# Border between two stages of an adapter FFN on one Trainium2 core: ffn weights split in two parts, block 1 prepared ahead, another start

## The chip, the cores and the metric

One core of one Trainium2 chip runs the whole program. The metric is the device time of one execution in microseconds; before the change three executions gave 289.32, 289.92 and 293.99, median 289.92.

## The reference

1,024 tokens (32 sequences of 32) of width 512 go through a gated FFN of inner width 1,376 whose three projections carry LoRA adapters (rank 16), chosen per sequence, then through a second dense layer with masks, and are added to x:

```python
def lora_add(base, inp, A, B):           # Ab, Bb: the sequence's own adapter
    t = jnp.einsum('bri,bni->bnr', Ab, inp)
    return base + jnp.einsum('bor,bnr->bno', Bb, t) * SCALE
...
gate = lora_add(jnp.einsum('bnh,fh->bnf', x, W_gate), x, A_gate, B_gate)
up = lora_add(jnp.einsum('bnh,fh->bnf', x, W_up), x, A_up, B_up)
act = jax.nn.silu(gate) * up
down = lora_add(jnp.einsum('bnf,hf->bnh', act, W_down), act, A_down, B_down)
...
dots = jax.nn.softmax(down @ centroids.T / TEMPERATURE, axis=-1)
hits = dots > THRESHOLD
query_sel, cluster_sel = jnp.any(hits, axis=1), jnp.any(hits, axis=0)
dense = down @ weight.T + bias
out = x + jnp.where(query_sel[:, None] & cluster_sel[assignments][None, :], dense, 0)
```

## The kernel before

**Stage 1, gate and up (to about 166 us).** Tokens go in 8 blocks of 128, two at a time (4 pairs), and the inner width in three thirds `j` of 512, 512 and 352. For each pair and third PE runs `project` for gate and up with both blocks `u` (L825), adds the LoRA part (`add_lora`, L842), ACT takes the silu, DVE multiplies (`times_up`), PE transposes the result (L802) and ACT copies it to `act_T`. All gate and up weights are loaded once and stay split in `w_split`; their raw copies are staged in `act_T`.

**Its first pair** is written out by hand: while the weights of the first third (8 pieces of 256 KB, `load_w0`) arrive, ACT and DVE split them piece by piece and PE follows. Ahead of that PE runs `WARM_UPS` = 32 small matmuls on a tile of ones, which POOL fills as its fourth instruction. `adapters_in` (L810) multiplies x by the adapters of both blocks, `a_raw`, whose 8 loads (`load_adapter`: read an index into a register, then one 64 KB DMA, L235 and L236) are issued by SP (6) and ACT (2). DVE then forms `t_split` (L608 to L614), which must come before the first `add_lora`. In DVE's order the low half of the first gathered b (`split_b_lo`, from POOL's first gather, L353) stands ahead of that.

**Stage 2, down and dense (from about 166.5 us).** For each block n: `down` over 11 chunks in three groups (`D_GROUPS`; L915), signalled by `d_group`, with operands `at_part` that ACT and DVE split from `act_T` group by group (`at_group_hi`, `at_group_lo`; semaphores `at_hi`, `at_lo`); the LoRA of the block before (`td_chain` on DVE, L680 to L684, then L922 and L930); its transposition (L937); and its dense product with the ffn weights (`dense`, L943). PE's `step(n)` starts with waits on `ad_lo` (the block's down-adapter, split) and on `at_lo` for its first group. The group operands have one buffer each: group k of block n+1 is split after `d_group` says that PE has done group k of block n.

**The border.** The ffn weights (4 chunks of 2×288 columns) are split into `ffn_split`, which lies where the weights of the third `j` = 2 were, so ACT waits for the last `up_done` of stage 1 and then does all of it in one instruction (L534; DVE's half L743). Behind it on ACT stand the load of the Exp table (L536), the adapter `ad_part_hi(1)`, `bd_part_hi(0)` and the three groups of block 1; behind it on DVE stand `onehot` (L747), `ad_part_lo(1)`, `bd_part_lo(0)` and the same three groups.

**The end.** DVE evacuates the dense product adding the bias (L694, L698), POOL adds x (`add_x`, L360, after `dense_out` of the block), and a masked copy (L791) waits for `mask_ready` and POOL's `y_done`. The last block's softmax decision (`decide`, L724 to L726) comes ahead of the last count of hits on PE (L956), which the row mask (L1037) and all masked copies need.

Of the kernel before, what the change touches and what calls it, by code (L numbers as in the profile page):

```python
# [27 lines left out]
ALU = mybir.AluOpType  # L28
# [27 lines left out]
WARM_UPS = 32  # L56
# [6 lines left out]
def build(nc, xT, x_tok, idx, idx_rows, wgu, wdT, ffnT, a_gu, a_dn, b_gu, b_dn, bias, assign, out):  # L63
# [41 lines left out]
    ffn_split = w_split[:, W_OFF[2]:W_OFF[2] + HC * 4 * HALF].rearrange("p (c s n) -> p c s n", c=HC, s=2)  # L105
    assert FC * 2 * DN_ROW <= W_OFF[2] and HC * 4 * HALF <= HC * 4 * WIDTH[2]
# [54 lines left out]
    dense_done, dense_out, logits_out, y_done = (sem(n) for n in ("dense_done", "dense_out", "logits_out", "y_done"))  # L161
    last_logits = sem("last_logits")
    down_half = sem("down_half")
# [70 lines left out]
    def load_adapter(queue, u, n, b):  # L234
        l = queue.value_load(idx_sb[0:1, bass.ds(n * BPB + b, 1)], min_val=0, max_val=LORAS - 1)  # L235
        queue.dma_start(a_raw[:, u, b, :, :].rearrange("p c r -> p (c r)"),  # L236
                        a_gu[bass.ds(l, 1), :, :].rearrange("l p n -> (l p) n")).then_inc(ld_a[u], 16)
# [9 lines left out]
    def _(sp):  # L247
# [3 lines left out]
        def load_a(i, u, n, batches=range(BPB)):  # L251
            sp.wait_ge(ld_idx, 16)
            for b in batches:
                load_adapter(sp, u, n, b)
# [14 lines left out]
        load_w0(sp, 0, 1)  # L269
        sp.dma_start(idx_sb[0:1, :], idx.rearrange("(a n) -> a n", a=1)).then_inc(ld_idx, 16)  # L270
# [3 lines left out]
        for c in range(2):  # L274
            load_w0(sp, 1, c)
        load_a(0, 0, 0)
        load_a(0, 1, 1, batches=range(BPB - 2))
# [50 lines left out]
    def _(pool):  # L328
        pool.iota(lane[:, :], pattern=[[0, 1]], base=0, channel_multiplier=1).then_inc(rows_step, 1)
        pool.memset(ident[:, :], 0.0).then_inc(consts, 1)  # L330
        pool.memset(own_batch[:, :, :, :], LORA_SCALE).then_inc(consts, 1)
        pool.memset(ones[:, :], 1.0).then_inc(consts, 1)
        pool.wait_ge(consts, 3)
# [5 lines left out]
        pool.wait_ge(consts, 5)  # L339
# [740 lines left out]
```

## Time and profile before

| | us |
|---|---|
| three executions | 289.32, 289.92, 293.99 (median 289.92) |
| the profiled execution | 289.34 |
| its span, first to last instruction | 287.3 |
| PE busy with matmuls | 271.7 (95%) |
| DVE, ACT, POOL busy | 122.3, 105.8, 33.5 |

The profiled execution's time is 2.0 us above its span; launch and end lie around the span. A busy share is an average: PE at 95% leaves some 15 us, and where they lie is what the rows below are about. In a row of the timeline the number in brackets is how long the engine had been idle, and for what it waited by the profile.

### The profile page before, as it was taken

The numbers are of one execution on the slowest core, as the hardware profiler recorded it, in microseconds if no ns is written. First come the engines' busy times: TensorE is split into PE (matmuls) and PEld (weight loads), VectorE is DVE, ScalarE is ACT, GpSimd is POOL, SyncE is SP. The second block draws the span as 40 slices with busy tenths as digits, with TensorE's granted clock in tenths as the row PEclk, the third lists the DMA queues.
The fourth block names the chain that finished last, engine by engine and source line by source line (L and its number), as shares of the span: only waits on it lengthen the run. The fifth ranks groups of instructions, "written<-read, shape, count | busy, mean of one in ns | idle before, by whom it ended". The sixth has DMA issues, their size and how long they took to land.

```text
span 287.3 us, 4911 instructions
## 1 busy us (share of the span) xinstructions
PE 271.7 (95%) x1733; PEld 244.0 (85%) x1733; DVE 122.3 (43%) x223; ACT 105.8 (37%) x203; POOL 33.5 (12%) x39
## 2 busy tenths in 40 slices
PE   6998999999999999999999995999999999999980
PEld 5786888878798878888787994999999999999970
DVE  2748523202124030242172736353637365554676
ACT  5529335122223130352262729152432515141334
POOL 2111020100021000201000100203022130303011
PEclk9999999999999999999999999799999999999997
DMA  6889403231041257032005203304131221202007
GB/s 233 288 303 320 133 10 140 69 94 36 0 144 55 83 193 263 14 132 88 13 0 201 87 18 88 113 13 123 37 90 49 74 74 49 73 0 74 2 0 292
DMA packets 22511, 29.21 MB, mean 102 GB/s; under 512 B 2242, under 2 KB 14530, under 8 KB 22498
## 3 DMA queue, kind: packets, MB, share of 16 engines
q1 hardware_dynamic: 19282, 20.39, 22.1%
q0 software_dynamic: 2112, 7.73, 8.5%
q10 hardware_dynamic: 1104, 0.92, 1.0%
q8 instruction: 7, 0.11, 0.1%
q14 instruction: 6, 0.05, 0.0%
HBM read 26.94 MB, written 2.10 MB: 101 GB/s over the span
## 4 chain that ended last, share of the span: by engine, by line
PE 89%; DVE 3%; ACT 3%; issue 2%; DMA 1%; ACTq 0%; DVEq 0%; SPq 0%
PE bank L825 41%; PE bank L915 24%; PE bank L943 8%; PE bank L842 5%; PE bank L802 3%; PE bank L810 2%; DMA act_T<-wgu 1%; PE bank L930 1%; ACT w_split L229 1%; DVE w_split L232 1%; ACT bank L569 1%; PE bank L937 1%; PE bank L819 1%; DVE wd_raw L726 0%; PE bank L1020 0%
## 5 line engine op out<-in xcount | busy, mean ns | idle before, releaser
L825 PE MATMUL bank<-w_split,x_split 128*128 128x512 f32 (+1 forms) x576 | 129.8, 378 | 1.0 <-ACT w_split L229 1.0
L825 PEld LDWEIGHTS bank<-w_split,x_split 128*128 128x128 f32 x576 | 102.5, 190 | 19.3 <-issue 4.8
L915 PE MATMUL bank<-w_split,b_split 128*128 128x288 f32 (+1 forms) x336 | 49.4, 299 | 0.0
L915 PEld LDWEIGHTS bank<-w_split,b_split 128*128 128x128 f32 (+1 forms) x336 | 45.2, 189 | 0.0
L626 DVE TENSOR_TENSOR act_stage<-act_stage,bank 128x512 f32<-128x512 f32 (+1 forms) x24 | 14.1, 628 | 65.6 <-PE bank L842 53.2
L915 PE MATMUL bank<-w_split,at_first 128*128 128x288 f32 x192 | 28.5, 307 | 3.7 <-DVE at_first L232 3.7
L415 ACT ACTIVATE act_T<-bank 128x512 f32<-128x512 f32 (+5 forms) x32 | 13.9, 461 | 46.8 <-PE bank L802 46.8
L915 PEld LDWEIGHTS bank<-w_split,at_first 128*128 128x128 f32 x192 | 27.3, 199 | 4.1 <-DVE at_first L232 3.9
L409 ACT ACTIVATE act_stage<-bank 128x512 f32<-128x512 f32 (+1 forms) x24 | 12.0, 550 | 41.4 <-PE bank L842 41.4
L353 POOL DMA_INDIRECT b_raw<-b_gu,pair_rows x12 | 12.0, 1001 | 116.0 <-DVE b_split L232 98.7
L943 PE MATMUL bank<-w_split,b_split 128*128 128x288 f32 x168 | 24.2, 297 | 0.0
L943 PEld LDWEIGHTS bank<-w_split,b_split 128*128 128x128 f32 x168 | 22.8, 188 | 0.0
L360 POOL TENSOR_TENSOR act_T<-act_T 128x512 f32<-128x512 f32 x8 | 10.3, 1286 | 83.9 <-DVE act_T L698 73.4
L232 DVE TENSOR_TENSOR b_split<-act_T,b_split 128x512 fp32r<-128x512 f32 (+2 forms) x24 | 10.4, 464 | 21.9 <-ACT b_split L229 21.6
L842 PE MATMUL bank<-b_split,t_T 64*128 64x512 f32 (+1 forms) x144 | 18.2, 385 | 0.7 <-ACT t_T L404 0.7
L487 ACT ACTIVATE t_T<-bank 128x128 fp32r<-128x128 f32 x8 | 2.2, 277 | 42.4 <-PE bank L922 42.4
L842 PEld LDWEIGHTS bank<-b_split,t_T 64*128 64x128 f32 x144 | 12.2, 185 | 5.7 <-issue 3.4
L232 DVE TENSOR_TENSOR x_split<-x_raw,x_split 128x512 fp32r<-128x512 f32 x8 | 5.5, 692 | 23.1 <-ACT x_split L229 23.1
L368 POOL DMA_INDIRECT b_raw<-b_dn,b_rows x8 | 9.2, 1156 | 48.4 <-DVE b_split L232 28.4
L232 DVE TENSOR_TENSOR b_split<-b_raw,b_split 128x1024 fp32r<-128x1024 f32 (+1 forms) x12 | 13.3, 1111 | 3.1 <-ACT b_split L229 3.1
L232 DVE TENSOR_TENSOR w_split<-act_T,w_split 128x512 fp32r<-128x512 f32 (+2 forms) x16 | 13.3, 872 | 2.5 <-ACT w_split L229 2.5
L802 PE MATMUL bank<-ident,act_stage 128*128 128x128 f32 (+1 forms) x88 | 13.6, 273 | 0.5 <-DVE act_stage L626 0.5
(84 smaller groups left out, 227.8 us busy)
## 6 DMA issues: line engine op xcount, KB each, us to landing
act_T<-wgu SPq DMA_DIRECT2D x4, 512.0 KB, 5.8
wd_raw<-wdT SPq DMA_DIRECT2D x2, 1024.0 KB, 7.0
act_T<-x_tok SPq DMA_DIRECT2D x8, 256.0 KB, 2.6
out<-act_T SPq DMA_DIRECT2D x8, 256.0 KB, 2.2
a_raw<-a_gu SPq DMA_DIRECT2D x30, 64.0 KB, 1.8
x_raw<-xT SPq DMA_DIRECT2D x7, 256.0 KB, 2.7
act_T<-wgu SPq DMA_DIRECT2D x6, 256.0 KB, 4.8
act_T<-wgu SPq DMA_DIRECT2D x4, 352.0 KB, 6.5
```

The costliest lines, as they stand in the source:

```text
L232: return eng.tensor_tensor(dst, src, hi.bitcast(F32), ALU.subtract)
L353: pool.indirect_dma_start(out=b_raw[:, B_HOME[j], 0:2 * WIDTH[j]], out_offset=None, in_=b_gu[j], in_offset=bass.IndirectOffsetOnAxis(ap=pa ...
L360: pool.tensor_tensor(act_T[:, m, 0:H], act_T[:, m, 0:H], act_T[:, m, H:2 * H], ALU.add).then_inc(y_done, 1)
L368: pool.indirect_dma_start(out=bd_raw, out_offset=None, in_=b_dn, in_offset=bass.IndirectOffsetOnAxis(ap=b_rows[:, n:n + 1], axis=0)).then_ ...
L409: act.activation(act_stage[:, u, 0:WIDTH[j]], acc(j, 0, u), ACT.Silu).then_inc(silu_done, 1)
L415: last = act.activation(act_T[0:rws, 2 * i + u, k0 * P:(k0 + kn) * P], bank[7][0:rws, o:o + kn * P], ACT.Copy)
L626: dve.tensor_tensor(stage, stage, acc(j, 1, u), ALU.mult).then_inc(act_done, 1)
L802: last = pe.transpose(bank[7][0:w, k * P:(k + 1) * P], act_stage[:, u, k * P:k * P + w], ident[:, :])
L825: last = pe.matmul(acc(j, gu, u), x_part(u, xs, c), w_part(j, c, ws, gu), start=(c == 0 and (xs, ws) == (0, 0)), stop=False)
L842: last = pe.matmul(acc(j, gu, u), t_T[own, gu, ts, :], b_split[own, v, bs, gu * w:(gu + 1) * w], start=False, stop=(bs == 1))
L915: last = pe.matmul(bank[2 * q + half][:, 0:HALF], at_part(as_, k, k + 1)[0:r, :], wd_split[0:r, k, ws, wd_cols(q, half)], start=(k == 0 an ...
L943: last = pe.matmul(bank[4 + half][:, 0:cols], stationary[:, ds_, c * P:(c + 1) * P], ffn_split[:, c, ws, half * HALF:half * HALF + cols], ...
```

## The change

- **ffn weights.** `ffn_split` moves down by two chunks, so that its first two chunks lie in the area of the weights of `j` = 1, which is free one step of stage 1 earlier, and its last two in that of `j` = 2. The split is done in two parts: part 0 on ACT and DVE at the end of the last pair, behind the first two groups of block 0; part 1 right behind the last `silu` and `times_up`. `dense` waits for both.
- **The border's order.** `ad_part(1)` and `bd_part(0)` move up behind part 1, ahead of the last copies of stage 1 on ACT. Group 0 of block 1 is split on ACT right behind those copies, ahead of the Exp table; `onehot` on DVE goes behind the three groups.
- **The start.** `ones` is filled as POOL's second instruction and has a semaphore of its own; 42 warm-ups instead of 32. Block 1's x is loaded by SP behind the first two weight pieces (it was ACT's first instruction); the last two weight pieces are issued by SP (they were ACT's); block 1's four adapters are loaded by POOL (they were SP's and ACT's), behind POOL's constants and ahead of its first gather. PE takes the second weight chunk for block 0 before it turns to block 1; ACT and DVE split in that order.
- **Bias and x.** POOL sums bias + x into `act_T` as soon as block m's activations are no longer needed (`bias_and_x`), and DVE's evacuation adds this sum; POOL's add behind the evacuation is gone, and the masked copy waits for DVE's own semaphores.

```diff
-WARM_UPS = 32
+WARM_UPS = 42
-    ffn_split = w_split[:, W_OFF[2]:W_OFF[2] + HC * 4 * HALF].rearrange("p (c s n) -> p c s n", c=HC, s=2)
+    ffn_at = W_OFF[2] - HC // 2 * 4 * HALF
+    ffn_split = w_split[:, ffn_at:ffn_at + HC * 4 * HALF].rearrange("p (c s n) -> p c s n", c=HC, s=2)
...
@@ SP
         load_w0(sp, 0, 1)
+        load_x(0, 1, 1)
         sp.dma_start(idx_sb[0:1, :], idx.rearrange("(a n) -> a n", a=1)).then_inc(ld_idx, 16)
...
-        for c in range(2):
+        for c in range(HC):
             load_w0(sp, 1, c)
         load_a(0, 0, 0)
-        load_a(0, 1, 1, batches=range(BPB - 2))
...
@@ POOL
         pool.iota(lane[:, :], pattern=[[0, 1]], base=0, channel_multiplier=1).then_inc(rows_step, 1)
+        pool.memset(ones[:, :], 1.0).then_inc(ones_ready, 1)
         pool.memset(ident[:, :], 0.0).then_inc(consts, 1)
         pool.memset(own_batch[:, :, :, :], LORA_SCALE).then_inc(consts, 1)
-        pool.memset(ones[:, :], 1.0).then_inc(consts, 1)
...
+        pool.wait_ge(ld_idx, 16)
+        for b in range(BPB):
+            load_adapter(pool, 1, 1, b, ld_a_first)
         pool.wait_ge(rows_ready, 2)
...
-        def add_x(m):
-            pool.wait_ge(dense_out, m + 1)
+        def bias_and_x(m):
+            pool.wait_ge(at_lo, 3 * m + 3)
             pool.wait_ge(ld_xres, 16 * m + 16)
-            pool.tensor_tensor(act_T[:, m, 0:H], act_T[:, m, 0:H], act_T[:, m, H:2 * H], ALU.add).then_inc(y_done, 1)
+            pool.tensor_tensor(act_T[:, m, 0:H], bias_rep, act_T[:, m, H:2 * H], ALU.add).then_inc(xb_ready, 1)
...
-            if n >= 1:
-                add_x(n - 1)
-        add_x(BLOCKS - 1)
+            if n == 0:
+                pool.wait_ge(ld_bias, 16)
+            bias_and_x(n)
...
@@ ACT, first steps
             split_x_hi(0, 0, first=True)
-            split_w_hi(0, 0, 1)
+            split_w_hi(0, 0, 2)
             split_x_hi(0, 1, first=True)
-            split_w_hi(0, 1, 2)
-            load_w0(act, 1, 2)
-            split_w_hi(0, 2, 3)
-            load_w0(act, 1, 3)
-            split_w_hi(0, 3, HC)
-            act.wait_ge(ld_idx, 16)
-            load_adapter(act, 1, 1, BPB - 2)
-            split_w_hi(0, HC, HC + 1)
-            load_adapter(act, 1, 1, BPB - 1)
-            split_w_hi(0, HC + 1, 2 * HC)
+            split_w_hi(0, 2, 2 * HC)
...
@@ ACT, last pair and border
                     at_group_hi(0, 1)
+                    ffn_part_hi(0)
...
+        def ffn_part_hi(part):
+            act.wait_ge(ld_ffn, 16)
+            cs = slice(2 * part, 2 * part + 2)
+            split_hi(act, ffn_split[:, cs, 0, :], ffn_raw[:, cs, :]).then_inc(ffn_hi, 1)
...
-        act.dma_start(x_raw[:, 1, :, :], xT.rearrange("(c p) t -> p c t", p=P)[:, :, P:2 * P]).then_inc(ld_x[1], 16)
...
         silu(PAIRS - 1, THIRDS - 1, STEPS)
+        act.wait_ge(up_done, STEPS)
+        ffn_part_hi(1)
+        ad_part_hi(1, 1, 1)
+        bd_part_hi(0, 0)
         copy_actT(PAIRS - 1, THIRDS - 1, 0, STEPS)
         at_group_hi(0, 2)
         copy_actT(PAIRS - 1, THIRDS - 1, 1, STEPS)
-        act.wait_ge(up_done, STEPS)
-        act.wait_ge(ld_ffn, 16)
-        split_hi(act, ffn_split[:, :, 0, :], ffn_raw).then_inc(ffn_hi, 1)
-        act.wait_ge(consts, 6)
+        act.wait_ge(d_group, 1)
+        at_group_hi(1, 0)
         act.activation(warm[:, :], ident[:, 0:1], ACT.Exp)
-        ad_part_hi(1, 1, 1)
-        bd_part_hi(0, 0)
-
-        for k in range(3):
+        for k in range(1, 3):
             act.wait_ge(d_group, k + 1)
             at_group_hi(1, k)
...
@@ DVE (first steps in the order of ACT's; ffn_part_lo(0) behind at_group_lo(0, 1))
+        def ffn_part_lo(part):
+            dve.wait_ge(ffn_hi, part + 1)
+            cs = slice(2 * part, 2 * part + 2)
+            split_lo(dve, ffn_split[:, cs, 1, :], ffn_raw[:, cs, :], ffn_split[:, cs, 0, :]).then_inc(ffn_lo, 1)
...
-            dve.tensor_tensor(act_T[:, m, 0:HALF], bank[4][:, 0:HALF], bias_rep[:, 0:HALF], ALU.add).then_inc(dense_out, 1)
+            dve.tensor_tensor(act_T[:, m, 0:HALF], act_T[:, m, 0:HALF], bank[4][:, 0:HALF], ALU.add).then_inc(dense_out, 1)
...
         times_up(THIRDS - 1, STEPS)
+        ffn_part_lo(1)
+        ad_part_lo(1, 1)
+        bd_part_lo(0, 0)
         at_group_lo(0, 2)
-        dve.wait_ge(ffn_hi, 1)
-        split_lo(dve, ffn_split[:, :, 1, :], ffn_raw, ffn_split[:, :, 0, :]).then_inc(ffn_lo, 1)
-        dve.wait_ge(ld_bias, 16)
+        for k in range(3):
+            at_group_lo(1, k)
...
         dve.tensor_scalar(onehot, assign_rep, lane_f[0:CLUSTERS, :], None, ALU.is_equal).then_inc(onehot_ready, 1)
-        ad_part_lo(1, 1)
-        bd_part_lo(0, 0)
-        for k in range(3):
-            at_group_lo(1, k)
...
-            dve.wait_ge(y_done, k + 1)
+            dve.wait_ge(y_half, k + 1)
+            dve.wait_ge(dense_out, k + 1)
...
@@ PE
-            pe.wait_ge(consts, 3)
+            pe.wait_ge(ones_ready, 1)
...
+            pe.wait_ge(w_lo, 2)
+            chunk(0, 0, 0, 1)
             pe.wait_ge(x_lo, 2)
-            chunk(0, 0, 1, 0)
+            for c in range(2):
+                chunk(0, 0, 1, c)
...
-            pe.wait_ge(ffn_lo, 1)
+            pe.wait_ge(ffn_lo, 2)
```

## Rows read from the trace of the kernel before

**Rows 1.** Chain in order of time: start us, us, what

```profile
179.82 4.97 PE bank L915 x24
...
194.56 3.18 PE bank L915 x24
```

**Rows 2.** Stretches: us, busy us of each engine (instructions), PEclk, DMA share, GB/s

```profile
6.18:10.03 3.85, 3.85 (x9) 2.89 (x10) 3.61 (x8) 2.90 (x5) 0.05 (x1) 1.00 1.03 356
176.17:179.82 3.65, 0.00 (x0) 0.00 (x1) 3.65 (x6) 2.87 (x7) 0.38 (x1) 1.00 0.20 52
180.70:184.11 3.41, 3.41 (x17) 3.41 (x16) 0.76 (x5) 0.00 (x0) 1.02 (x1) 0.50 0.47 156
```

**Rows 3.** Timeline, PE at the border: start us, us, what [idle before <-releaser]

```profile
169.78 0.49 PE L802 MATMUL bank<-ident,act_stage 128*128 128x128 f32 x3
...
171.94 4.23 PE L915 MATMUL bank<-w_split,b_split 128*128 128x288 f32 x30
```

**Rows 4.** Timeline, ACT at the border

```profile
164.18 0.62 ACT L229 ACTIVATE b_split<-act_T 128x512 fp32r<-128x512 f32 x1
...
166.12 0.82 ACT L409 ACTIVATE act_stage<-bank 128x352 f32<-128x352 f32 x2 [1.31 <-PE bank L842]
...
170.31 0.54 ACT L415 ACTIVATE act_T<-bank 128x256 f32<-128x256 f32 x2 [3.37 <-PE bank L802]
...
172.65 2.13 ACT L229 ACTIVATE w_split<-wd_raw 128x2304 fp32r<-128x2304 f32 x1
...
174.80 1.28 ACT L536 ACT_TABLE_LOAD   x1
...
176.21 0.77 ACT L229 ACTIVATE w_split<-b_raw 128x704 fp32r<-128x704 f32 x1
```

**Rows 5.** Timeline, DVE at the border

```profile
166.68 0.95 DVE L626 TENSOR_TENSOR act_stage<-act_stage,bank 128x352 f32<-128x352 f32 x2 [0.79 <-ACT act_stage L409]
...
171.38 0.62 DVE L232 TENSOR_TENSOR b_split<-act_T,b_split 128x256 fp32r<-128x256 f32 x2 [3.75 <-ACT b_split L229]
...
174.82 2.56 DVE L232 TENSOR_TENSOR w_split<-wd_raw,w_split 128x2304 fp32r<-128x2304 f32 x1 [2.81 <-ACT w_split L229]
...
177.29 0.47 DVE L747 TENSOR_SCALAR wd_raw<-wd_raw,lane_f 64x512 bf16<-64x512 int32 x1
...
177.69 0.88 DVE L232 TENSOR_TENSOR w_split<-b_raw,w_split 128x704 fp32r<-128x704 f32 x1
...
179.09 0.68 DVE L232 TENSOR_TENSOR at_first<-act_T,at_first 128x512 fp32r<-128x512 f32 x1
```

**Rows 6.** Timeline of the first 32 us, four engines

```profile
1.60 3.59 PE L849 MATMUL bank<-ones 128*128 128x128 bf16 x32 [1.60 <-POOL ones L332]
...
4.04 0.91 SPq L241 DMA_DIRECT2D act_T<-wgu  x2
...
6.18 11.61 PE L825 MATMUL bank<-w_split,x_split 128*128 128x512 f32 x42 [0.99 <-ACT w_split L229]
...
6.70 5.91 SPq L236 DMA_DIRECT2D a_raw<-a_gu  x6
...
15.55 1.22 DVE L232 TENSOR_TENSOR b_split<-b_raw,b_split 128x1024 fp32r<-128x1024 f32 x1 [2.46 <-ACT b_split L229]
...
19.61 0.49 DVE L608 TENSOR_TENSOR t_masked<-bank,own_batch 128x128 f32<-128x128 f32 x2 [2.84 <-PE bank L810]
```

**Rows 7.** Line 353, all its gathers: duration ns min/median/max, first and last start

```profile
L353 POOL DMA_INDIRECT b_raw<-b_gu,pair_rows x12: 932/940/1498, 10.0 to 130.0; - x12
```

**Rows 8.** Timeline, POOL at the border

```profile
179.44 2.29 POOL L368 DMA_INDIRECT b_raw<-b_dn,b_rows  x1 [19.09 <-DVE x_split L232]
```

**Rows 9.** Line 726, all its instructions: duration ns min/median/max

```profile
L726 DVE SCALAR_TENSOR_TENSOR wd_raw<-row_sum,wd_raw x3: 225/559/1275, 266.3 to 275.9; 128x64 bf16<-128x64 f32 x2, 128x384 bf16<-128x384 f32 x1
```

**Rows 10.** Timeline, the end

```profile
275.79 1.27 POOL L360 TENSOR_TENSOR act_T<-act_T 128x512 f32<-128x512 f32 x1 [13.46 <-DVE act_T L698]
...
277.20 0.24 PE L956 MATMUL bank<-ones,wd_raw 128*64 128x128 bf16 x1 [0.70 <-DVE wd_raw L726]
```

More of the change, by code:

```diff
@@ L104, in build @@
     wd_split = w_split[:, 0:FC * 2 * DN_ROW].rearrange("p (k s n) -> p k s n", k=FC, s=2)
-    ffn_split = w_split[:, W_OFF[2]:W_OFF[2] + HC * 4 * HALF].rearrange("p (c s n) -> p c s n", c=HC, s=2)
-    assert FC * 2 * DN_ROW <= W_OFF[2] and HC * 4 * HALF <= HC * 4 * WIDTH[2]
+    ffn_at = W_OFF[2] - HC // 2 * 4 * HALF
+    ffn_split = w_split[:, ffn_at:ffn_at + HC * 4 * HALF].rearrange("p (c s n) -> p c s n", c=HC, s=2)
+    assert FC * 2 * DN_ROW <= ffn_at
     b_flat = b_split[:, :, :, :].rearrange("p u s n -> p (u s n)")
@@ L160, in build @@
     bd_done, down_copied, downT_done, dnT_hi, dnT_lo = (sem(n) for n in ("bd_done", "down_copied", "downT_done", "dnT_hi", "dnT_lo"))
-    dense_done, dense_out, logits_out, y_done = (sem(n) for n in ("dense_done", "dense_out", "logits_out", "y_done"))
+    dense_done, dense_out, logits_out, xb_ready = (sem(n) for n in ("dense_done", "dense_out", "logits_out", "xb_ready"))
     last_logits = sem("last_logits")
+    y_half = sem("y_half")
+    ones_ready = sem("ones_ready")
+    ld_a_first = sem("ld_a_first")
     down_half = sem("down_half")
@@ L232, in split_lo, with load_adapter @@
         return eng.tensor_tensor(dst, src, hi.bitcast(F32), ALU.subtract)
-    def load_adapter(queue, u, n, b):
+    def load_adapter(queue, u, n, b, loaded):
         l = queue.value_load(idx_sb[0:1, bass.ds(n * BPB + b, 1)], min_val=0, max_val=LORAS - 1)
         queue.dma_start(a_raw[:, u, b, :, :].rearrange("p c r -> p (c r)"),
-                        a_gu[bass.ds(l, 1), :, :].rearrange("l p n -> (l p) n")).then_inc(ld_a[u], 16)
+                        a_gu[bass.ds(l, 1), :, :].rearrange("l p n -> (l p) n")).then_inc(loaded, 16)
     def load_w0(queue, gu, c):
@@ L661, in pair @@
                     at_group_lo(0, 1)
+                    ffn_part_lo(0)
         def at_group_lo(n, q):
@@ L693, in evacuate_first @@
                 dve.tensor_copy(logits[:, bass.ds(m, 1), :].rearrange("p a c -> p (a c)"), bank[5][:, H - HALF:HALF]).then_inc(logits_out, 1)
-            dve.tensor_tensor(act_T[:, m, HALF:H], bank[5][:, 0:H - HALF], bias_rep[:, HALF:H], ALU.add)
+            dve.wait_ge(xb_ready, m + 1)
+            dve.tensor_tensor(act_T[:, m, HALF:H], act_T[:, m, HALF:H], bank[5][:, 0:H - HALF], ALU.add).then_inc(y_half, 1)
         def evacuate_second(m):
             dve.wait_ge(dense_done, 2 * m + 2)
-            dve.tensor_tensor(act_T[:, m, 0:HALF], bank[4][:, 0:HALF], bias_rep[:, 0:HALF], ALU.add).then_inc(dense_out, 1)
+            dve.tensor_tensor(act_T[:, m, 0:HALF], act_T[:, m, 0:HALF], bank[4][:, 0:HALF], ALU.add).then_inc(dense_out, 1)
         def step(n, q):
@@ L807, in adapters_in @@
                 pe.wait_ge(ld_x[v], 16 * i + 16)
-                pe.wait_ge(ld_a[v], 16 * BPB * (i + 1))
+                if v == 0:
+                    pe.wait_ge(ld_a[0], 16 * BPB * (i + 1))
+                elif isinstance(i, int) and i == 0:
+                    pe.wait_ge(ld_a_first, 16 * BPB)
+                else:
+                    pe.wait_ge(ld_a[1], 16 * BPB * i)
                 for c in range(HC):
@@ L858, in first_step @@
             chunk(0, 0, 0, 0, products=((0, 1),))
+            pe.wait_ge(w_lo, 2)
+            chunk(0, 0, 0, 1)
             pe.wait_ge(x_lo, 2)
-            chunk(0, 0, 1, 0)
+            for c in range(2):
+                chunk(0, 0, 1, c)
             for gu in range(2):
-                for c in range(HC):
-                    if gu == c == 0:
-                        continue
+                for c in range(0 if gu else 2, HC):
                     if gu and c == HC - 1:
```

16 lines of the change are left out of this document (8 added, 8 removed).

## The prediction

> **What bounds the kernel now.** I read the chain of waits first: PE works through nearly all of it (it is busy 95% of the span), so what can be won lies where PE stands still or runs slowly. The stretches show three such places. The other 33 take (11.61 - 3.85) / 33 = 0.24 each. The third is the end, where PE waits 0.70 us for a small DVE instruction [rows 10]. Elsewhere the chain is PE back to back; no edit there can gain.
>
> **The border.** PE ends block 0 at 171.94 + 4.23 = 176.17 [rows 3] and waits for the low half of block 1's first group, which DVE starts at 179.09 and ends at 179.77 [rows 5]. What stands ahead of it: on ACT the ffn split (2.13 from 172.65), the Exp table (1.28), the adapter (0.77) and bd [rows 4]; on DVE, fed by these, the ffn low half (2.56), onehot (0.47), the adapter (0.88) and bd [rows 5]. I follow both queues in the new order.
>
> ACT is idle 1.31 us before the silu at 166.12 and 3.37 before the copy at 170.31 [rows 4]. Part 0 (half of 2.13, so 1.07) begins when the split at 164.18 ends (164.80) and is done at 165.87: hidden. Part 1 begins behind the silu, at 166.94; with the adapter (0.77) and bd (128x512, priced as the split at 164.18: 0.62) it ends at 169.4, again before 170.31: hidden. The copies at 172.2 end at 172.77 as before; group 0 of block 1 then takes 0.62, to 173.4. Its own wait, for PE's first group of block 0, is long met: those products end with the transposition at 169.78 [rows 3].
>
> DVE ends its group splits about 165.9 and does part 0 in 1.28, to 167.2. That moves `times_up` from 166.68 [rows 5] by 0.5; PE's transposition of its result comes only at 169.78 [rows 3] and `times_up` ends at 168.15, so 1.6 is left. Part 1 (1.28), adapter (0.88) and bd (0.68) end at 171.0, before the split at 171.38, ahead of which DVE had been idle 3.75 [rows 5]. Group 0 of block 1 is ready on DVE at 173.4 + 0.7 = 174.1, while PE asks for it at 176.17. So the wait goes with 2.1 us to spare, PE never idles, and the slow stretch goes too. Worth: 3.65 + (4.97 - 3.18) = **5.4 us**.
>
> What is late next: the td chain of block 0. Its input is there at 176.17; ACT and DVE must first split the third group of block 1, which waits for the same signal (0.6 each, as the split at 171.38), then onehot (0.47) and three instructions on 64 columns (0.225 each by the shortest of [rows 9], an estimate): about 178.6. PE wants it 24 products on, at 176.17 + 3.18 = 179.35. Some 0.7 us is left; a POOL add in the way (1.27 [rows 10]) would cost at most 0.6.
>
> **Bias and x.** In the end DVE's decision for the last block (L726) takes 1.275 us; its shortest, on the same 64 columns, 0.225 [rows 9]. It starts with POOL's add of x, 275.79 to 277.06 [rows 10], and ends with it. The add no longer stands there. DVE gets 1.05 us back; PE's wait, as the profile models its ends, is 0.70 [rows 10]. The row mask and the eight masked copies follow directly on that count, so the end moves by 0.70 to 1.05: I take **0.9**. The adds go into the steps, one per step as before; each waits for a group split and a load of x that both come a whole step before the evacuation that reads the sum, and no gather waits for it longer than that load. DVE's evacuations read the sum where they read the bias: same cost.
>
> **The start.** Ten more warm-ups at 3.59 / 32 = 0.11 are 1.1 us; starting about 0.4 earlier (two POOL fills no longer ahead, an estimate) they end near 5.9, where the first product was at 6.18 [rows 6]. So PE starts 0.3 us earlier and without the 0.99 us gap. If the clock then rises by the time the first products run, the nine cost 9 x 0.24 instead of 3.85: 1.7 us. Best case 2.0; worst, nothing.
>
> The queues: SP gains one load of x and two of weights (0.45 each by the row at 4.04) and loses two adapter loads (1.1 each by the row at 6.70), so the second third's weights go out about 0.9 earlier. ACT loses five DMAs and two index reads, so its splits come no later. POOL is the one that pays: four adapter loads now stand ahead of the first gather, which began at 10.0 [rows 7]. No row shows a plain load on POOL. Below: 1.1 each as on SP. Above: SP's 1.1 with its 0.3 of issue (an estimate) replaced by the longest gather, 2.29 [rows 8], so 3.1. The nearest row is the median gather, 0.94 [rows 7], and it gives 1.1 to 1.7, by whether POOL reads the next index meanwhile; I take 1.5. The index arrives near 5.7 (SP's first adapter DMA, 6.70, less one such period). So the gather begins at 10.1, **11.7** or 18.1. DVE's low half of the gathered b ended at 16.77 and DVE then waited 2.84 us for PE's adapter products [rows 6]. A gather 1.7 late therefore leaves 1.1 us of that, which caps the start's gain at 1.1, as `t_split` and the first LoRA products cannot come earlier. I take **1.0**; ends: +2.0, and 8.1 - 2.84 = 5.3 lost.
>
> Sum: 289.34 (the profiled execution, 2.0 over its span) - 5.4 - 0.9 - 1.0 = **282.0 us**. That execution lies beside two of the three shown, 289.32 and 289.92; against their median of 289.92 the forecast is 2.7% less. The bound of what can be told from no change is 2%, here 284.1.
>
> **Rivals.**
> (a) *POOL's loads are starved.* While they are issued DVE subtracts almost without pause (3.61 of 3.85 us [rows 2]), and a gather beside such work took 2.29 where the median is 0.94 [rows 7, 8]. At 3.1 per load the start loses 5.3. PE would then idle for that long and come back at half clock, another 1.8 (the price at the border): 289.34 - 5.4 - 0.9 + 5.3 + 1.8 = 290.1, slower than before; from 2.9 us per load on it decides the sign. Against it: of the twelve gathers of the first stage the median took 0.94 and the longest 1.50 [rows 7], and the 2.29 stands alone. 6%. [...] No run here shows a plain load on POOL yet.
> (b) *The clock does not rise earlier,* or the gather comes 2.8 late: the start gives nothing, 283.0, and with a little lost up to 284.5. For it: PE was busy 3.59 us with warm-ups and the clock stayed low for another 3.85 of products; how far the gap of 0.99 caused that, the trace can't say. 15%. [...]
> (c) *A new wait at the border:* the td chain or group 1 of block 1, behind the Exp table, comes late. 0.6 to 1.5 us: 282.6 to 283.5; if PE still stands 2 us or more there, 284 to 286. Against it the 2.1 and 0.7 us above. 13%.
> (d) *The change doesn't do what it says:* some part of the ffn split isn't hidden, for instance because its raw copy lands late. Then ACT's queue ends where it ended and 5.4 stays: 287.4. That load was issued in the stage before. 2%.
> (e) *The whole start is won* (loads at 1.1 and an early rise): 289.34 - 5.4 - 1.05 - 2.0 = 280.9, and 280.0 with earlier data. 14%.
> The forecast itself, 281.2 to 283.0: 50%.
>
> **How the numbers follow.** The forecast, (e), (b) and the near part of (c) lie between 280.0 and 285.3, some 88%; outside are (a), (d), the far part of (c) and what I haven't thought of. Faster by over 2% (under 284.1) are the forecast, (e), most of (b) and of (c): 0.81. Within 2%: (a), (d), the rest, 0.17. Slower by over 2%, above 295.7, needs (a) at more than twice its price: 0.02.
>
> **What would show it.** Border: PE busy through 172 to 180 with granted clock 1.00, and the ffn split as two instructions on ACT inside its two idle stretches. Wrong, if PE has a wait at L915 or L922 there. End: L726 at 0.23 for the last block and no POOL add beside it. Start: the first 512-column product near 5.9; products at 0.23 apart before 10 us; POOL's first gather near 11.7; DVE's t_masked (L608) near 18.5 instead of 19.61. The forecast is wrong above all if the gather begins later than 13, or if PE stops at the border.

## The result and the profile after

The changed kernel takes 288.71 us (median of 20 runs, 287.50 to 289.83) against 290.48 for the kernel before in the runs beside it: ratio 0.9937, 95% interval 0.9915 to 0.9959. That is a gain of 0.6%, no difference by the 2% bound, and outside the forecast range of 280.0 to 285.3. The profiled execution took 288.59 us with a span of 286.9; before it was 289.34 and 287.3. So the two profiles differ by 0.4 us of span, where 7.3 were forecast. Some executions of a kernel are in a slower state, and as medians here are of all its runs but ratios of its fast runs alone, a quotient of two medians can differ a little from the ratio given.

**The border went as forecast.** The chain of waits of the changed kernel (start us, us, what) has PE back to back, with the 30 products of block 0 and the 24 of block 1 in one piece:

```profile
178.08 7.18 PE bank L929 x54
```

The 24 now take 3.36 in PE's timeline, with no idle time ahead, and PE finds the td chain's result ready for its transposition (no wait in brackets at L936):

```profile
177.83 4.23 PE L929 MATMUL bank<-w_split,b_split 128*128 128x288 f32 x30
181.90 3.36 PE L929 MATMUL bank<-w_split,at_first 128*128 128x288 f32 x24
185.10 0.27 PE L936 MATMUL bank<-ident,t_split 128*128 128x128 f32 x1
```

The stretches that answer to [rows 2] (us, busy us of each engine with instructions, PEclk, DMA share, GB/s) have the clock at 1.00 where it was 0.50:

```profile
178.08:182.30 4.22, 4.22 (x34) 4.22 (x33) 1.74 (x2) 3.28 (x7) 1.45 (x2) 1.00 0.39 105
182.30:185.30 3.00, 3.00 (x25) 3.00 (x24) 1.80 (x7) 0.41 (x2) 1.07 (x1) 1.00 0.48 117
```

On ACT the split of the ffn weights is two instructions ahead of the copies that answer to [rows 4]:

```profile
170.59 1.16 ACT L233 ACTIVATE w_split<-wd_raw 128x1152 fp32r<-128x1152 f32 x1
...
172.72 1.17 ACT L233 ACTIVATE w_split<-wd_raw 128x1152 fp32r<-128x1152 f32 x1
```

and on DVE, as in [rows 5], block 1's first group is ready at 179.21 + 0.69 = 179.90. PE asks for it at 181.90: 2.0 us to spare, where 2.1 were forecast.

```profile
179.21 0.69 DVE L236 TENSOR_TENSOR at_first<-act_T,at_first 128x512 fp32r<-128x512 f32 x1 [1.31 <-ACT at_first L233]
...
184.16 0.23 DVE L692 TENSOR_TENSOR t_split<-t_masked,t_split 128x64 f32<-128x64 f32 x1
```

**The end went as forecast too.** DVE's decision for the last block has lost POOL's add beside it: 0.23 us for 1.27, and PE's products behind it have no wait where [rows 10] had 0.70:

```profile
276.34 0.23 DVE L735 SCALAR_TENSOR_TENSOR wd_raw<-row_sum,wd_raw 128x64 bf16<-128x64 f32 x1
...
276.72 0.30 PE L970 MATMUL bank<-ones,wd_raw 128*64 128x128 bf16 x2
```

**The start lost what the two had won.** The chain of the changed kernel runs, in its first 32 us, through POOL's loads and then through the gather:

```profile
10.68 0.51 issue
11.19 0.53 POOL a_raw L240
11.73 0.30 issue
12.03 9.31 DMA b_raw<-b_gu,pair_rows
21.37 1.06 ACT b_split L233
22.53 1.23 DVE b_split L236
23.75 0.41 DVE t_masked L610 x2
...
25.09 1.10 PE bank L832 x4
26.21 0.61 ACT t_T L411
26.86 2.93 PE bank L855 x12
```

The gather is issued at 12.03, close to the forecast 11.7, but lands 9.31 us later; before, it landed 4.4 us after its issue at 9.98 (POOL's timeline of before, and the view of that one gather):

```profile
9.98 1.11 POOL L353 DMA_INDIRECT b_raw<-b_gu,pair_rows  x1 [7.06 <-DVE b_rows L586]
```

```profile
DMA to landing us min/median/max: 4.4/4.4/4.4
```

`t_masked` stands at 23.67 for 19.61 [rows 6]: 4.1 us late. PE waits 4.61 us, and its clock falls:

```profile
25.09:31.40 6.31, 5.62 (x20) 3.92 (x21) 4.60 (x5) 5.19 (x7) 0.00 (x0) 0.50 0.89 310
```

From the transposes of t to the next step's first transposition (25.09 to 33.35) PE now needs 8.26 us; before it was 6.40 (21.11 to 27.51). Sum of the loss: (25.09 - 21.11) + (8.26 - 6.40) = 5.8 us, and the second pair's adapter products begin at 57.04 where they began at 51.14: 5.9. So the account closes: -5.4 - 0.9 + 5.9 = -0.4 of span (5.4 and 0.9 are the forecast's terms; the first run below measures them).

POOL's timeline shows its four loads 1.14 to 1.19 us apart, SP's (the row with SPq) that the second third's 2 MB of weights begin at 11.41, ahead of the gather (the eight are these four and the four of the next third, which begin at 21.18):

```profile
7.71 0.73 POOL L240 DMA_DIRECT2D a_raw<-a_gu  x1 [4.67 <-issue]
...
12.03 1.24 POOL L360 DMA_INDIRECT b_raw<-b_gu,pair_rows  x1 [0.30 <-issue]
```

```profile
11.41 11.53 SPq L268 DMA_DIRECT2D act_T<-wgu  x8
```

Before, the same weights began at 12.65, behind the gather:

```profile
12.65 9.98 SPq L264 DMA_DIRECT2D act_T<-wgu  x8
```

The DMA queues of that stretch, 13.0 to 16.5 us (packets, MB, share of the 16 engines; q1 is SP's queue with the weights, q0 POOL's with the gather):

```profile
q1 hardware_dynamic: 344, 1.22, 93.6%
q0 software_dynamic: 8, 0.01, 2.2%
```

and from 16.5 to 21.4:

```profile
q1 hardware_dynamic: 240, 0.84, 42.5%
q0 software_dynamic: 144, 0.52, 26.1%
```

The 8 packets can't be the gather's own. In the trace of before, where POOL's queue holds nothing but this gather, it is 144 packets of 0.52 MB (queues from 10.0 to 14.4 us):

```profile
q0 software_dynamic: 144, 0.52, 38.6%
```

Here all 144 fall behind 16.5, so the 8 are left from POOL's adapter loads. For 3.5 us the gather moves nothing; then its 0.52 MB share the engines with what is left of the weights.

**Theory 1**: the gather is late because the weights are in the DMA queues ahead of it. **Rival 1**: it is late because POOL's own queue holds the four adapter loads ahead of it. A third view, that the border's gain was given back later in the kernel, is tested by the first run.

### The profile page after: what moved, and what is told of

Its sections match the earlier page's. It is cut to its first block, busy times and chain, and to the rows that moved or that the text cites. A ratio compares the mean times of both kernels' runs of the same rounds, so it can differ in the third digit from the quotient of the medians.

```text
span 286.9 us, 4934 instructions
## 1 busy us (share of the span) xinstructions
PE 271.1 (94%) x1743; PEld 243.3 (85%) x1743; DVE 116.7 (41%) x224; ACT 106.1 (37%) x204; POOL 34.9 (12%) x43
## 4 chain that ended last, share of the span: by engine, by line
PE 88%; DMA 4%; ACT 2%; issue 1%; DVE 1%; POOLq 1%; SPq 1%; POOL 0%; ACTq 0%; DVEq 0%
PE bank L838 39%; PE bank L929 24%; PE bank L957 8%; PE bank L855 7%; PE bank L810 3%; DMA b_raw<-b_gu,pair_rows 3%; PE bank L823 2%; PE bank L944 1%; DMA idx_sb<-idx 1%; PE bank L951 1%; ACT bank L571 1%; PE bank L832 1%; POOLq L239 1%; PE bank L1034 0%; DVE b_split L236 0%
## 5 line engine op out<-in xcount | busy, mean ns | idle before, releaser
L628 DVE TENSOR_TENSOR act_stage<-act_stage,bank 128x512 f32<-128x512 f32 (+1 forms) x24 | 14.1, 628 | 66.0 <-PE bank L855 54.4
L929 PE MATMUL bank<-w_split,at_first 128*128 128x288 f32 x192 | 26.9, 296 | 0.0
L929 PEld LDWEIGHTS bank<-w_split,at_first 128*128 128x128 f32 x192 | 25.8, 188 | 0.2 <-issue 0.2
L855 PE MATMUL bank<-b_split,t_T 64*128 64x512 f32 (+1 forms) x144 | 19.5, 405 | 0.7 <-ACT t_T L411 0.7
L236 DVE TENSOR_TENSOR b_split<-act_T,b_split 128x512 fp32r<-128x512 f32 (+2 forms) x24 | 11.3, 500 | 19.7 <-ACT b_split L233 19.2
L855 PEld LDWEIGHTS bank<-b_split,t_T 64*128 64x128 f32 x144 | 13.0, 196 | 6.1 <-issue 3.4
L375 POOL DMA_INDIRECT b_raw<-b_dn,b_rows x8 | 8.6, 1074 | 69.8 <-DVE x_split L236 41.2
L233 ACT ACTIVATE b_split<-b_raw 128x1024 fp32r<-128x1024 f32 (+1 forms) x12 | 11.7, 973 | 8.4 <-DMA b_raw<-b_gu,pair_rows 8.4
L367 POOL TENSOR_TENSOR act_T<-wd_raw,act_T 128x512 f32<-128x512 f32 x8 | 10.3, 1286 | 36.7 <-DMA act_T<-x_tok 36.7
```

The costliest lines, as they stand in the source:

```text
L233: return eng.activation(dst, src, ACT.Copy)
L236: return eng.tensor_tensor(dst, src, hi.bitcast(F32), ALU.subtract)
L367: pool.tensor_tensor(act_T[:, m, 0:H], bias_rep, act_T[:, m, H:2 * H], ALU.add).then_inc(xb_ready, 1)
L628: dve.tensor_tensor(stage, stage, acc(j, 1, u), ALU.mult).then_inc(act_done, 1)
L855: last = pe.matmul(acc(j, gu, u), t_T[own, gu, ts, :], b_split[own, v, bs, gu * w:(gu + 1) * w], start=False, stop=(bs == 1))
L929: last = pe.matmul(bank[2 * q + half][:, 0:HALF], at_part(as_, k, k + 1)[0:r, :], wd_split[0:r, k, ws, wd_cols(q, half)], start=(k == 0 an ...
```

## The experiments

Twelve kernels ran. Times are medians; ratios are to the kernel before, run beside them (289.9, 290.0, 289.9 and 290.9 us in the four groups). Line numbers shift by a few from kernel to kernel.

**Old start, new border and end.** All hunks of the change but those of the first loads, first steps and warm-ups.

> The changed kernel with the first loads, the first steps and the warm-ups of the kernel before; border, and bias + x summed ahead, as changed. If the start alone lost what the border and the end gained, the time is the 290.5 us of before less 5.4 (3.65 of gap and 1.79 of low clock) and less 0.9: 284.2 us, 0.978 of before; the gather of block 0's adapters lands about 4.4 us after its issue, and the first pair ends as early as before. If instead the border's gain is given back later in the kernel, it stays at 287 to 289 us.

Measured: 283.48 us, 0.9766 (0.9716 to 0.9816). Span 281.2 against 287.3, second pair's adapter products 51.33 against 51.14: 6.3 us won behind the start, as 5.4 + 0.9. Nothing is given back later. The two terms can be told apart by a DVE instruction between the border and the last block's decision, in the timelines of before and of this run:

```profile
271.60 0.21 DVE L715 TENSOR_REDUCE row_max<-wd_raw 128x1 f32<-128x64 f32 x1
```

```profile
266.36 0.21 DVE L731 TENSOR_REDUCE row_max<-wd_raw 128x1 f32<-128x64 f32 x1
```

It stands 5.24 us earlier, 5.4 with the 0.2 that this run's first pair was late; the span ends 6.1 earlier, so 0.9 is won behind it.

**New start alone**, on the kernel before.

> The kernel before with the changed start alone (loads, first steps, warm-ups); border and end as before. If the start alone costs: the second pair's adapter products stood at 57.20 us in the changed kernel and at 51.30 before, so 290.5 + 5.9 = 296.4 us, 1.020 of before. If the loss belongs to how the start and the border act together, 290 to 292 us.

Measured: 295.48 us, 1.0183 (1.0126 to 1.0239). The start alone costs 1.8%, and the two parts add up: 0.9766 x 1.0183 = 0.9945, the change has 0.9937.

**The weights behind the gather**, in the changed kernel.

```diff
+        sp.wait_ge(ld_b[0], 16)
         for c in range(HC):
             load_w(1, c)
```

> The changed kernel, but SP waits for the first gather to land before it issues the 2 MB of the next weight block. Theory 1 (these weights, issued 0.6 us ahead of the gather, fill the DMA engines): the gather lands 4 to 5 us after its issue at about 12.0 us in place of 9.3, the t chain on VectorE starts at 18.5 to 19.5 us in place of 23.7, and the time falls by 3 to 5 us to 284 to 286 us, unless the weights, now issued at about 16.5, are awaited. Rival 1 (the gather is late because the four adapter loads stand ahead of it in POOL's own queue): it still takes 8 us or more, the weights start after it at 20 us or later, and the time is 290 us or above.

Measured: 288.89 us, 0.9957 (0.9923 to 0.9991). The mechanism came out as theory 1 has it, the time as neither. With POOL's four loads still ahead of it, the gather was issued at 12.07 and landed 4.3 us later, as this view of the line and POOL's and ACT's timelines show:

```profile
DMA to landing us min/median/max: 4.3/4.3/4.3
```

```profile
12.07 1.32 POOL L361 DMA_INDIRECT b_raw<-b_gu,pair_rows  x1 [0.31 <-issue]
```

```profile
16.44 1.06 ACT L233 ACTIVATE b_split<-b_raw 128x1024 fp32r<-128x1024 f32 x1 [3.91 <-DMA b_raw<-b_gu,pair_rows]
...
33.15 1.06 ACT L233 ACTIVATE b_split<-b_raw 128x1024 fp32r<-128x1024 f32 x1 [5.41 <-DMA b_raw<-b_gu,pair_rows]
```

Rival 1 falls: POOL's loads alone do not make the gather late. `t_masked` began at 19.23, before its old 19.61, with a gather issued 2.09 us later than before. The same run shows when a gather moves if nothing is beside it. From 13.2 to 14.1 us the DMA engines carry nothing at all, and from 14.1 to 16.4 they carry the gather:

```profile
DMA packets 0, 0.00 MB, mean 0 GB/s; under 512 B 0, under 2 KB 0, under 8 KB 0
```

```profile
q0 software_dynamic: 144, 0.52, 66.3%
```

So its first packet comes about 2.0 us after the issue, with nothing on the engines for the last 0.9 of them, and about 4.5 in the changed kernel, where all 144 lie behind 16.5. Of the 4.9 us that the gather lost, some 2.5 lie ahead of its first packet and the rest in sharing the engines.

Two things ate the gain. The weights, now issued at 16.43, were late, and PE waited 0.35 and 1.48 us (0.49 at the second place before). And one gather later the same happened again: the second was issued at 24.68 beside the third third's weights (from 24.44), took 8.4 us, and PE stood for it and came back at the low pace:

```profile
28.68 0.66 PE L811 MATMUL bank<-ident,act_stage 128*128 128x128 f32 x4 [1.48 <-DVE act_stage L629]
...
36.19 1.08 PE L811 MATMUL bank<-ident,act_stage 128*128 128x128 f32 x4 [4.11 <-ACT act_T L423]
36.93 5.34 PE L839 MATMUL bank<-w_split,x_split 128*128 128x512 f32 x12
```

So the same wait, on the next gather.

**Block 1's adapters on SP**, in the changed kernel; none on POOL, so the weights go out at 16.1 us.

```diff
         load_a(0, 0, 0)
+        for b in range(BPB):
+            load_adapter(sp, 1, 1, b, ld_a_first)
...
-        for b in range(BPB):
-            load_adapter(pool, 1, 1, b, ld_a_first)
```

> The changed kernel with the four adapter loads of block 1 issued by SP behind those of block 0, none by POOL. The gather is then issued at about 10.5 us and the weights at 14 to 16 us. Theory 1 and rival 1 both give a gather that lands at about 15 us (4.4 after its issue), a t chain from 18 to 19 us and 283.5 to 285.5 us. If the gather takes 8 us or more here, neither is the cause, and it is the order of the other first loads that slows it.

Measured: 286.31 us, 0.9875 (0.9836 to 0.9914), just above the range. The gather landed 5.0 us after 10.62 and `t_masked` began at 19.12; what is missing is the second gather again, for which PE waits 1.47 us ahead of 31.85.

**POOL's loads behind the gather**, in the changed kernel, one profile.

```diff
                 in_offset=...).then_inc(ld_b[j], 16)
+            if g == 0:
+                for b in range(BPB):
+                    load_adapter(pool, 1, 1, b, ld_a_first)
```

> The changed kernel with POOL's four adapter loads behind the first gather in its queue, the 2 MB of weights still issued by SP at about 11.4 us. The gather is then issued at about 10.5 us, 0.9 ahead of the weights. Theory 1: what counts is whether the gather's packets are in the DMA queues before the weights'; a lead of 0.9 us gives a landing between the 4.4 us of before (lead 2.7) and the 9.3 of the changed kernel (lead -0.6), and the nearer to 4.4 the sooner the gather's packets get out. Rival 1 (POOL's own queue): nothing stands ahead of the gather, so 4.4 us. The adapters land late in either case, so the time itself (285 to 291 us) tells nothing.

Measured: 285.65 us, once. The gather was issued at 10.36, 1.6 us ahead of the weights (SP was later than expected, at 11.96), and landed after 5.0:

```profile
DMA to landing us min/median/max: 5.0/5.0/5.0
```

A lead of 1.6 us was enough here, although the 2 MB then run beside the gather. By itself this run doesn't part the two theories.

**The weights first**, in the old-start kernel, one profile: no plain load on POOL, but the weights ahead of all adapter loads.

```diff
+        for c in range(HC):
+            load_w(1, c)
         load_a(0, 0, 0)
         load_a(0, 1, 1, batches=range(BPB - 2))
-        for c in range(HC):
-            load_w(1, c)
```

> The run with the old start (283.5 us) with one order turned round: SP issues the 2 MB of the next weight block ahead of the adapter loads of blocks 0 and 1. POOL does nothing but the gather, issued at about 9.5 us; the weights go out at about 7.5 to 9.5 us. Theory 1: the gather takes 7 us or more from issue to landing in place of 4.4, though no adapter load is in POOL's queue; the t chain starts at 21 us or later and the time rises by 1.5 to 5 us to 285 to 288.5 us. Rival 1 (POOL's adapter loads make the gather late): 4 to 5 us, and only the adapters' own later issue (2 us) shows: 284 to 285 us.

Measured: 285.81 us, once. The weights began at 5.01, the gather at 9.84, and it took 7.8:

```profile
DMA to landing us min/median/max: 7.8/7.8/7.8
```

`t_masked` began at 22.41. Here the adapters were late as well (PE waited 2.09 us for them, then did its adapter products to 22.4), so the time can't be put down to the gather; its landing can. With the run that held the weights back, this shows theory 1 from both sides: POOL's loads without the weights leave 4.3 us, the weights without POOL's loads make 7.8. Whether POOL's loads add something once the weights are there (9.3 to 10.0 us in the three kernels with both) these runs do not separate.

**Early warm-ups** (the tile of ones written first, 42 warm-ups) in the old-start kernel, and then also **the changed order of the first splits and products**.

> The old-start run (283.5 us) with the constant of the warm-ups written first and 42 warm-ups in place of 32, all loads where they were. Expected of the early rise of the clock: TensorE's first 42 products, which took 11.9 us with the old warm-ups and 10.5 in the changed kernel, shrink by 0.3 to 1.4 us, and the pair's end with them: 282.2 to 283.2 us, ratio to before 0.973 to 0.976. Rival: those products wait for the weights' splits, not for the clock, and the time stays at 283.5 us.

> The run with the early warm-ups, and also the changed order of the first splits and products (weight pieces 0 and 1 split together ahead of block 1's x, the product of piece 1 for block 0 ahead of block 1's). The rest of the start is that of before: block 1's x on ACT's own queue, the adapters on SP and ACT. Expected: the first products have one idle stretch less, 0.1 to 0.5 us off, so 282 to 283 us; rival: x of block 1 comes later than pieces 0 and 1 need it, and block 1's products wait: 0 to 0.5 us more.

Measured: 283.10 us, 0.9747 (0.9717 to 0.9778), and 284.89, 0.9795 (0.9754 to 0.9835). The first can't be told from the old-start run. In the profile of the second the first products are faster (`t_masked` at 19.17 against 19.85 with the old start), and yet the time is above the 282 to 283 us expected: ACT's and PE's timelines show the second gather again, issued at 21.36, 0.25 us behind the first of the third third's weights.

```profile
29.43 1.06 ACT L233 ACTIVATE b_split<-b_raw 128x1024 fp32r<-128x1024 f32 x1 [3.76 <-DMA b_raw<-b_gu,pair_rows]
```

```profile
32.48 0.63 PE L816 MATMUL bank<-ident,act_stage 128*128 128x128 f32 x4 [2.07 <-ACT act_T L419]
```

**The second gather earlier**, in that kernel, in two ways: released by the first piece of the second third's weights in place of the third, or right behind the first gather.

```diff
             if g == 1:
-                pool.wait_ge(ld_w[1][HC - 2], 16)
+                pool.wait_ge(ld_w[1][0], 16)
```

> The run with early warm-ups and the changed order of the first products (284.9 us), in which the second gather, issued at 21.4 us beside the 1.4 MB of the weights for the third step (21.1 to 22.4), landed 8.1 us later and TensorE stood 2.07 us before 32.48. Here POOL issues this gather when the first piece of the second weight block has landed, 2 to 3 us ahead of the third step's weights. If a gather is late because of weights ahead of it in the queues, it now lands before 26.5 us and the 2.07 us go: 282 to 283 us, 0.973 of before, below the run with early warm-ups alone. If it is late because any large transfer runs beside it (the second block's last pieces do), it lands at 27 us or later and 1 us or less is won: 284 to 285.

> The same kernel with the second gather right behind the first in POOL's queue, at about 12 us, ahead of the second weight block (SP issues it from 12.8 us). The 0.5 MB of this gather then go ahead of the weights: the first weight piece of the second step lands 1 to 1.5 us later than the 18.6 us there, the second gather by 17 us. The 2.07 us of waiting go, and up to 1 us comes back where the second step waits for its weights: 282 to 284 us.

Measured: 282.29 us, 0.9731 (0.9682 to 0.9781), and 282.76, 0.9749 (0.9699 to 0.9799). In the first the gather is issued at 19.76, 2.2 us ahead of the weights, lands after 5.2 and PE's 2.07 us are gone:

```profile
19.76 1.10 POOL L357 DMA_INDIRECT b_raw<-b_gu,pair_rows  x1 [8.20 <-DMA act_T<-wgu]
```

```profile
30.09 0.63 PE L816 MATMUL bank<-ident,act_stage 128*128 128x128 f32 x4
```

In the other, the second gather is issued at 11.95, right behind the first and 1.0 us ahead of the second third's weights; it takes 6.8 us, to 18.75 where 17 was expected, and PE's wait is gone as well.

These are the fastest kernels of the study, 2.1% under the changed one by the two ratios (0.9731 and 0.9937); from the old-start and the early-warm-up runs their intervals don't part them.

**The wait filled.** 80 products of the warm-up's kind ahead of the transposes of t, in the changed kernel.

```diff
+            for _ in range(80):
+                pe.matmul(bank[7][:, 0:P], ones[:, :], ones[:, :], start=True, stop=True)
             adapters_T(0)
```

> The changed kernel with 80 products of the warm-up's kind on TensorE in the wait of 4.6 us ahead of the transposes of t; their results are used by nothing. Prices the part of the start's loss that is clock: from the transposes to the next step's first transpose the changed kernel took 8.26 us (25.09 to 33.35), the old-start run 6.39 (21.27 to 27.66). If the granted clock stays at 1.00 through the wait, that stretch shrinks by 1.9 us and the time goes from 288.7 to 286.8 us, 0.987 of before. If these products don't hold the clock, or delay the transposes, 288.7 us or more.

Measured: 287.36 us, 0.9904 (0.9873 to 0.9935). In PE's timeline the same instructions are at full pace behind the fill:

```profile
20.45 4.64 PE L885 MATMUL bank<-ones 128*128 128x128 bf16 x80
25.68 0.63 PE L832 MATMUL bank<-ident,t_split 128*128 128x128 f32 x4 [0.59 <-DVE t_split L616]
26.99 1.65 PE L855 MATMUL bank<-b_split,t_T 64*128 64x512 f32 x12 [0.69 <-ACT t_T L411]
...
32.06 0.66 PE L810 MATMUL bank<-ident,act_stage 128*128 128x128 f32 x4 [0.47 <-DVE act_stage L628]
```

The stretch is 32.06 - 25.68 = 6.38 us for 8.26: 1.9 us of the start's loss were clock. The median fell by 1.35, but this interval and the changed kernel's overlap; the rows carry the price, not the medians. The gather took 9.9 us here and the transposes came 0.6 later, so 1.3 of the 1.9 are left at the second pair's adapter products (55.70 for 57.04).

**Both gathers ahead**, the changed kernel with two edits: block 1's adapters on SP and the earlier release of the second gather.

> The changed kernel with two edits: block 1's adapter loads issued by SP, as in the run of 286.3 us, and the second gather issued when the first piece of the second weight block has landed. In the run of 286.3 the first gather landed in time (the t chain stood at 19.1 us) and the second, issued beside the third step's weights, cost TensorE 1.47 us ahead of 31.85 in its profiled execution. If late gathers are all that the changed start lost, both now land ahead of the weights beside them and the time is that of the best runs, 282 to 284 us, 0.973 to 0.98 of before. If the rest of the changed start (block 1's x in SP's queue, weights of the second block issued at 16 us) costs as well, 284.5 us or more.

Measured: 283.38 us, 0.9744 (0.9705 to 0.9783), in the range. The first gather took 4.3 us, the second was issued at 20.71 and waited for 0.23. So the changed start, with block 1's x in SP's queue and its order of splits, is as good as the old one once both gathers are ahead of the weights.

The first gather's landing in all fourteen kernels, by the lead of its issue on the weights':

| kernel | POOL loads ahead | weights issued | gather issued | landed after |
|---|---|---|---|---|
| changed, both gathers ahead | none | 16.38 | 10.33 | 4.3 |
| changed, block 1's adapters on SP | none | 16.07 | 10.62 | 5.0 |
| changed, weights behind the gather | 4 | 16.43 | 12.07 | 4.3 |
| early warm-ups and order, second gather earlier | none | 13.37 | 10.05 | 5.5 |
| old start | none | 12.91 | 9.64 | 4.9 |
| early warm-ups and order, second gather behind first | none | 12.95 | 10.04 | 4.9 |
| before | none | 12.65 | 9.98 | 4.4 |
| early warm-ups | none | 13.18 | 10.54 | 4.6 |
| early warm-ups and order | none | 12.79 | 10.47 | 4.7 |
| changed, POOL's loads behind | none | 11.96 | 10.36 | 5.0 |
| changed | 4 | 11.41 | 12.03 | 9.3 |
| changed, wait filled | 4 | 11.30 | 12.01 | 9.9 |
| new start alone | 4 | 11.29 | 12.01 | 10.0 |
| old start, weights first | none | 5.01 | 9.84 | 7.8 |

With a lead of 1.6 us or more the gather lands after 4.3 to 5.5 us, with the weights ahead of it after 7.8 to 10.0.

## Why the prediction was wrong, step by step

**Border: right.** 5.4 forecast and 5.4 measured in the old-start run; no idle time and no low clock there in the changed kernel. The margins held (2.0 us for 2.1 at block 1's first group; the td chain ends at 184.39 and PE asks at 185.10, 0.7 for 0.7), so rivals (c) and (d) fall.

**Bias and x: right.** L735 at 0.23 for the last block as forecast, and 0.9 won behind the row maximum in the old-start run.

**The start: wrong in sign, -1.0 forecast, +5.9 measured.** The step that failed is "a gather 1.7 late therefore leaves 1.1 us of that": it took the gather to land as long after its issue as before. The same part had found that the second third's weights "go out about 0.9 earlier", 12.65 - 0.9 = 11.75, and put the gather at 11.7; it booked the first as a gain and never set the two numbers beside each other. They meet: the gather fell from 2.7 us ahead of 2 MB to 0.6 behind them, and took 4.9 us more. Without these, its issue 2.05 later would have cost nothing against the 2.84 us that DVE had to spare [rows 6], as the run with the weights behind the gather shows (`t_masked` at 19.23); with them 2.05 + 4.9 - 2.84 = 4.1, which is what `t_masked` is late. The low clock behind PE's wait is the other 1.9. The sign that the prediction set for itself, a gather that begins later than 13, did not show: the begin was the wrong thing to watch, the landing was late.

Two of its other numbers for the start need a word. The gather's issue at 12.03 for 11.7 is in part luck: the loads stood 1.14 to 1.19 us apart where 1.5 each was taken, but the first was issued only at 7.71, the index having landed at 6.13 for 5.7 and POOL having read it for another 1.6 us. And the first product missed its mark, 6.83 where 5.9 was forecast and 6.18 stood before, as the first weight piece landed late: ACT's split of it, which waits for its DMA, begins at 6.06 for 5.41 before (and at 4.54 in the run with both gathers ahead, whose first loads on SP are the same, so this moves from execution to execution):

```profile
1.34 3.82 PE L862 MATMUL bank<-ones 128*128 128x128 bf16 x42 [1.34 <-POOL ones L334]
6.83 10.47 PE L838 MATMUL bank<-w_split,x_split 128*128 128x512 f32 x42 [1.68 <-ACT w_split L233]
```

The gap behind the warm-ups, which the change was to close, grew from 0.99 to 1.68 us. PE still reached its adapter products at 17.14 for 17.63, 0.5 us won ahead of the gather, and the gather's lateness swallowed it.

The trace of before had the price. The same view as [rows 7] ends in a line that the prediction left aside (us from issue to landing, min/median/max of the twelve gathers):

```profile
DMA to landing us min/median/max: 3.4/4.3/8.7
```

The 8.7 is its third gather, issued at 21.43 amid the third third's weights (SP's eight from 12.65 to 22.63) and 1.25 us behind the second gather in POOL's own queue, so it is a bound and not a clean price; the second, issued at 20.18, took 5.9. A range with 8.7 - 4.4 = 4.3 us for the gather in it would have reached past 285.3.

**Rival (a)** gave 290.1, near the measured 288.7, by a mechanism that did not occur: POOL's loads were not starved, though DVE subtracted through most of them: they stood 1.14 to 1.19 us apart. In the run with POOL's loads behind the gather the last two are issued at 13.94 and 15.09, 1.15 apart, while DVE does nothing (13.53 to 16.54): the same pace. What (a) had right is what a late gather costs, PE's wait and then its low clock, 1.8 forecast and 1.9 measured.

**Rivals (b) and (e)**, the clock at the start: the first products were faster (10.47 us for 42 against 11.61), but the runs can't tell what the warm-ups are worth, 283.10 against 283.48. In the changed kernel's profile the 42 warm-ups take 0.09 us each, in that of the early-warm-ups run 0.11 (4.66 us), so whether the pace rises within them differs from profile to profile. The changed kernel thus had what (e) asked for, loads at about 1.1 and an early rise, and the start lost all the same.

## What to carry to other kernels

When an edit moves a transfer, write down the new issue time of every other transfer near it and compare them: what counts is not only how late a load is issued, but which large load it falls behind (here a gather issued 0.6 us behind 2 MB took 4.9 us more than one issued 2.7 us ahead of it). Take the time from issue to landing from the line's own landing row, its worst case too, before calling a later issue hidden. And look at the gathers behind it: in three runs here a first gather in time only handed the wait to the second.

## What the runs showed of the hardware

A gather on POOL's queue issued 0.6 us behind the first of 2 MB of weights on SP's queue moved none of its 144 packets from 13.0 to 16.5 us, while the weights moved 344, although the two are different queues. From 17 to 19 us both moved side by side, the gather 99 packets (0.40 MB) and the weights 123 (0.44 MB). No run here shows what the gather waited for in the 3.5 us up to 16.5, so why its first packet comes 2.5 us later beside the weights than in the run that held them back stays open.

The shortest lead of the first gather on the second third's weights was 1.6 us, and with it the gather landed in 5.0 us. That the lead it needs is of the size of its own way to the first packet, 2.0 us in the run that held the weights back, is the author's estimate. What is issued shortly behind a gather may count as well. The second gather was issued 0.2 us behind the first of the third third's four weight pieces in eleven kernels. It landed after 7.5 to 8.4 us in the five where all pieces went out within 1.4 us (24.44, 24.82, 25.30 and 25.77 with the weights behind the gather), and after 5.2 to 7.2 in the six where SP paused a microsecond or more behind the second or third piece (19.93, 20.32, then 21.72 and 22.20 before). No run varies this alone.

PE's granted clock stayed at 1.00 (20.45 to 25.20 us) through the wait of 4.6 us when it was filled with small products, and the work behind it took 6.38 us in place of 8.26, also at 1.00; unfilled, it was 0.50 behind the wait (25.09 to 31.40).

The two paces of PE can be read in columns. The first nine products of 512 columns took 0.43 us each before [rows 2], 1.2 columns a ns. In the changed kernel's PE timeline, behind the start, 24 products of 512 columns take 5.71 us and 12 take 3.00, so 0.226 us each, and the 54 of 288 columns at the border take 7.18 us, 0.133 each: 224 columns more cost 0.093 us, 2.4 columns a ns. The prediction's 1.2 and 2.4 GHz are these two paces, an estimate that counts one column a cycle.
